# Graph attention, first layer: softmax denominators as separate bfloat16 products of three parts, and moved clears and lookups

### Which function is being tuned?

```python
feat = (x @ W).reshape(n_nodes, H, D)
el = jnp.einsum('nhd,hd->nh', feat, attn_l)
er = jnp.einsum('nhd,hd->nh', feat, attn_r)
e = jax.nn.leaky_relu(el[src] + er[dst], NEG_SLOPE)
m = jax.ops.segment_max(e, dst, num_segments=n_nodes)
ex = jnp.exp(e - m[dst])
denom = jax.ops.segment_sum(ex, dst, num_segments=n_nodes)
alpha = ex / denom[dst]
out = jax.ops.segment_sum(alpha[:, :, None] * feat[src], dst, num_segments=n_nodes)
return out.reshape(n_nodes, H * D)
```

### What was edited?

- The ones leave the feature rows, which now have 512 columns; the DRAM table, the gathers, the multiplication and the staging tile shrink with them. The clear of the ones in the staging tile goes.
- A slot's products are now two float32 matmuls of 512 columns (before: four of 260) and two bfloat16 matmuls of 24 columns. The 24 columns are the 8 exponentials in three bfloat16 parts that add up to the float32 value. The bfloat16 one-hots are the upper halves of the float32 one-hots, read with a stride.
- VectorE makes the three parts every four slots: three operations of 64 elements a partition beside the copy that was there. The addition to the accumulator has 536 columns instead of 520. At the end the three sums are added.
- GpSimd clears its part of the accumulator ahead of its gathers instead of after the first twenty. VectorE's clear of its own part moves from before the slots into slot 2.
- Four lookups of the second half, instead of nine, stand ahead of the slots; two of them are read in pauses in which VectorE waited. The others are spread one every 1.75 slots instead of every 1.85.
- A load of a small mask tile is issued somewhat later, and three small tiles are placed elsewhere.

```diff
-W1 = 520
+W1 = 512
+WA = W1 + 24
...
-        t2 = dram("t2", [NP, 520])
+        t2 = dram("t2", [NP, W1])
...
+        ohs = oh[:, :, :, :].rearrange("p a b c -> p (a b c)").bitcast(BF16)[:, 1::2].rearrange("p (a b c) -> p a b c", a=4, b=2)
...
+        ex3 = a4[:, 544:928].rearrange("p (q k z h) -> p q k z h", q=8, k=2, z=3)
+        ex3b = a4[:, 544:928].bitcast(BF16)[:, 1::2].rearrange("p (q k z h) -> p q k z h", q=8, k=2, z=3)
+        exb = a4[:, 928:1056].rearrange("p (q w) -> p q w", q=8)
+        exbb = a4[:, 928:1056].bitcast(BF16)[:, 1::2].rearrange("p (q w) -> p q w", q=8)
+        oht = a4[:, 1056:1312].rearrange("p (k n) -> p k n", k=2)
...
-                for _ in largest(0, lambda: ()):
+                early = iter(AFTER[-1])
+                def one_more():
+                    found_b(next(early))
+                    yield
+                for _ in largest(0, one_more):
                     pass
-                e.wait_ge(*V.last())
-                e.memset(acc1[:, 0:3136], 0.0).then_inc(*V.inc("acc clear"))
+                for i in early:
+                    found_b(i)
...
-            for i in AFTER[-1]:
-                found_b(i)
...
-                d = acc1[:, bass.ds(b * W1, W1)].rearrange("p (u w) -> p u w", u=2)
-                e.tensor_tensor(d, d, pbig[RING["slot", s][0]].rearrange("p (u w) -> p u w", u=2)[:, :, 0:260], ALU.add).then_inc(head_add, 1)
+                d = acc1[:, bass.ds(b * WA, WA)]
+                e.tensor_tensor(d, d, pbig[RING["slot", s][0]][:, 0:WA], ALU.add).then_inc(head_add, 1)
...
-                    e.tensor_copy(exps_ps[:, s % 8:s % 8 + n, :], exb[:, s % 8:s % 8 + n, :]).then_inc(head_ex, 1)
+                    q0, q1 = s % 8, s % 8 + n
+                    ex = exb[:, q0:q1, :]
+                    parts = [ex3[:, q0:q1, :, z, :] for z in range(3)]
+                    by_head = lambda t: t.rearrange("p q (k h) -> p q k h", k=2)
+                    e.tensor_tensor(parts[1], by_head(ex), by_head(exbb[:, q0:q1, :]), ALU.subtract).then_inc(*V.inc("second parts"))
+                    e.tensor_copy(parts[0], by_head(ex)).then_inc(*V.inc())
+                    e.tensor_copy(exps_ps[:, q0:q1, :], ex).then_inc(head_ex, 1)
+                    e.wait_ge(*V("second parts"))
+                    e.tensor_tensor(parts[2], parts[1], ex3b[:, q0:q1, :, 1, :], ALU.subtract).then_inc(*V.inc(("parts of ex", s // 4)))
+                    e.wait_ge(*V.last())
                     e.wait_ge(head_ex, s // 4 + 1)
+                if s == 2:
+                    e.memset(acc1[:, 0:3136], 0.0).then_inc(*V.inc("acc clear"))
...
-            AFTER.setdefault(-1 if i_ < LOOKS_A + 9 else int((i_ - LOOKS_A - 9) * 1.85), []).append(i_)
+            AFTER.setdefault(-1 if i_ < LOOKS_A + 4 else int((i_ - LOOKS_A - 4) * 1.75), []).append(i_)
...
-                for u in range(2):
-                    for k in range(2):
-                        t = e.matmul(pbig[b][:, 512 * u:512 * u + 260], oh[:, so, k, :], hrows[2 * r + k][:, 260 * u:260 * (u + 1)],
-                                     start=(k == 0), stop=(k == 1))
+                if so == 0:
+                    e.wait_ge(*V("parts of ex", s // 4))
+                for k in range(2):
+                    e.matmul(pbig[b][:, 0:W1], oh[:, so, k, :], hrows[2 * r + k], start=(k == 0), stop=(k == 1))
+                for k in range(2):
+                    t = e.matmul(pbig[b][:, W1:WA], ohs[:, so, k, :], ex3b[:, s % 8, k, :, :].rearrange("p z h -> p (z h)"),
+                                 start=(k == 0), stop=(k == 1))
                 t.then_inc(head_mm, 1)
...
+            e.memset(acc1[:, 3136:6400], 0.0).then_inc(pool_clear, 1)
+            e.wait_ge(*V("leaky", 0))
+            e.memset(acc1[:, 6400:], 0.0).then_inc(pool_clear, 1)
             e.wait_ge(*V("cin", 0))
             for s in range(NR):
                 gather_heads(s)
-            e.memset(acc1[:, 3136:6400], 0.0).then_inc(pool_clear, 1)
-            e.wait_ge(*V("leaky", 0))
-            e.memset(acc1[:, 6400:], 0.0).then_inc(pool_clear, 1)
             for s in range(NR, NS):
                 gather_heads(s)
```

More of the change, by code:

```diff
@@ L194, in program @@
         mt_d = dram("mt_d", [NHEX, P, HX])
-        a0 = sb("a0", [P, 13000])
+        a0 = sb("a0", [P, NB * WA])
         a1 = sb("a1", [P, NB, D])
@@ L199, in program @@
         a3 = sb("a3", [P, 6400])
-        a4 = sb("a4", [P, 2080])
+        a4 = sb("a4", [P, 2048])
         a5 = sb("a5", [P, 1792])
@@ L233, in program @@
         oh = sb("oh", [P, 4, 2, P])
-        oht = sb("oht", [P, 2, P])
-        exb = sb("exb", [P, 8, 16])
         yt = sb("yt", [P, 2, 512])
@@ L338, in program @@
         obo = a1f[:, TB * D + 2560:TB * D + 3840].bitcast(F8).rearrange("p (u n) -> p u n", u=2)
-        staged = a4[:, 0:2080].rearrange("p (u n) -> p u n", n=520)
+        staged = a4[:, 0:4 * W1].rearrange("p (u n) -> p u n", n=W1)
+        ex3 = a4[:, 544:928].rearrange("p (q k z h) -> p q k z h", q=8, k=2, z=3)
[3 more added lines that the diff above has]
+        oht = a4[:, 1056:1312].rearrange("p (k n) -> p k n", k=2)
         hpair = [a3[:, 2 * W1 * i:2 * W1 * (i + 1)] for i in range(6)] + [wts[:, 2 * W1 * i:2 * W1 * (i + 1)] for i in range(4)]
@@ L345, in program @@
         acc1 = a0[:, :]
-        a13 = acc1.rearrange("p (b h w) -> p b h w", h=8, w=65)
+        a13 = acc1.rearrange("p (b w) -> p b w", w=WA)
         etmp = a3[:, 0:4096].rearrange("p (u n) -> p u n", n=512)
@@ L782, in vector @@
             e.memset(obb[:, :, 16 * P:GW], 0.0).then_inc(*V.inc("obb"))
-            e.memset(staged.rearrange("p u (h w) -> p (u h) w", w=65)[:, :, 64:65], 1.0).then_inc(*V.inc("stage ones"))
             def ends_of_nodes():
@@ L1166, in vector @@
                         e.wait_ge(ex_in[(s + i) % 8], 16 * (s // 8 + 1))
-                    e.tensor_copy(exps_ps[:, s % 8:s % 8 + n, :], exb[:, s % 8:s % 8 + n, :]).then_inc(head_ex, 1)
+                    q0, q1 = s % 8, s % 8 + n
[8 more added lines that the diff above has]
+                    e.wait_ge(*V.last())
                     e.wait_ge(head_ex, s // 4 + 1)
+                if s == 2:
+                    e.memset(acc1[:, 0:3136], 0.0).then_inc(*V.inc("acc clear"))
                 bv = hpair[r].rearrange("p (h d) -> p h d", h=16)
-                e.tensor_tensor(bv, bv, col(exps_ps[:, s % 8, :], 65), ALU.mult).then_inc(head_mul, 1)
+                e.tensor_tensor(bv, bv, col(exps_ps[:, s % 8, :], 64), ALU.mult).then_inc(head_mul, 1)
                 if s >= 2:
@@ L1180, in vector @@
             e.wait_ge(head_add, NS)
-            e.tensor_scalar(den[:, :, :], a13[:, :, :, 64], 1e-30, None, ALU.max).then_inc(*V.inc())
+            den3 = a13[:, :, W1:WA].rearrange("p b (z h) -> p b z h", z=3)
+            e.tensor_tensor(den[:, :, :], den3[:, :, 0], den3[:, :, 1], ALU.add).then_inc(*V.inc())
+            e.wait_ge(*V.last())
+            e.tensor_tensor(den[:, :, :], den[:, :, :], den3[:, :, 2], ALU.add).then_inc(*V.inc())
+            e.wait_ge(*V.last())
+            e.tensor_scalar(den[:, :, :], den[:, :, :], 1e-30, None, ALU.max).then_inc(*V.inc())
             e.wait_ge(*V.last())
@@ L1186, in vector @@
                 u = 2 * (b % 4)
-                blk = a13[:, b, :, 0:64]
+                blk = a13[:, b, 0:W1].rearrange("p (h d) -> p h d", h=8)
                 o, xx = (etmp[:, u + i, :].rearrange("p (h d) -> p h d", h=8) for i in range(2))
@@ L1334, in scalar @@
                             elif o == 0:
-                                e.wait_ge(*V("stage ones"))
-                            e.activation(staged[:, u, :].rearrange("p (h w) -> p h w", w=65)[:, :, 0:64],
-                                         bank(7).rearrange("p (h w) -> p h w", w=64), ACT.Copy).then_inc(act_keep, 1)
+                                e.wait_ge(*V("obb"))
+                            e.activation(staged[:, u, :], bank(7), ACT.Copy).then_inc(act_keep, 1)
                     if number == 1:
@@ L2036, in sync @@
                 e.wait_ge(st_out[u], 16 * len(range(u, NB, 4)))
-            e.dma_start(msmall, mt_d[NHEX - 1, :, :]).then_inc(msmall_in, 16)
             def mpiece_load(q):
@@ L2049, in sync @@
                 one_hots_back(1, g)
+            e.dma_start(msmall, mt_d[NHEX - 1, :, :]).then_inc(msmall_in, 16)
             e.wait_ge(*V("look", 1))
```

### What does the profiler show before the change?

How to read it: one execution, slowest core, us unless ns; L and a number is a source line. 1 busy time by engine, 2 the same in 40 slices (tenths; PEclk the granted TensorE clock), 3 DMA queues, 4 the chain that set the end, 5 groups by cost and what they waited for, 6 DMA issues and landing times.

```text
span 3002.4 us, 51543 instructions
## 1 busy us (share of the span) xinstructions
PE 2581.0 (86%) x18059; PEld 1930.6 (64%) x18059; DVE 2345.1 (78%) x3121; ACT 1279.4 (43%) x3089; POOL 1010.1 (34%) x1235
## 2 busy tenths in 40 slices
PE   4777777899989999889499999787777777978999
PEld 2666666444445555589488888665555555767888
DVE  7999999688533444488799999987777777787776
ACT  7888888011000111200155555465555554404443
POOL 3000000011210222300577777777777775001100
PEclk8999999999989999999799999999999999959999
DMA  5444444643447778322488888677787876163453
GB/s 146 176 177 176 176 177 176 209 134 123 149 126 270 253 261 260 108 99 58 132 234 229 233 227 228 176 223 217 218 217 217 217 218 190 33 185 109 150 162 102
DMA packets 311101, 538.20 MB, mean 179 GB/s; under 512 B 108482, under 2 KB 213460, under 8 KB 310596
## 3 DMA queue, kind: packets, MB, share of 16 engines
q1 hardware_dynamic: 241700, 309.63, 31.4%
q0 software_dynamic: 69152, 225.28, 26.2%
HBM read 420.89 MB, written 115.11 MB: 179 GB/s over the span
## 4 chain that ended last, share of the span: by engine, by line
PE 63%; DVE 25%; issue 4%; ACT 3%; DMA 3%; POOL 1%; SPq 0%; DVEq 0%; ACTq 0%; POOLq 0%
PE ps L1715 26%; PE ps L1496 15%; PE ps L1703 9%; DVE a L586 9%; PE ps L1632 6%; DVE a L581 4%; DVE a L582 3%; PE ps L1400 3%; PE ps L1630 2%; DVE a L830 2%; PE ps L1522 1%; DVE a L621 1%; DVE a L856 1%; ACT oht L1365 1%; DMA a<-ot_d 1%
## 5 line engine op out<-in xcount | busy, mean ns | idle before, releaser
L1824 POOL DMA_INDIRECT a<-t,mid x502 | 490.6, 977 | 331.9 <-DVE cin L940 167.5
L1496 PE MATMUL ps<-a 128*128 128x512 f32 x1200 | 554.6, 602 | 13.3 <-DVE a L763 13.3
L1715 PE MATMUL ps<-a,oh 128*128 128x260 f32 x2008 | 488.8, 391 | 88.1 <-issue 47.7
L1365 ACT ACTIVATE oht<-iota,mid 128x128 f32<-128x128 f32 x830 | 333.3, 402 | 447.2 <-PE ps L1715 403.8
L1715 PEld LDWEIGHTS ps<-a,oh 128*128 128x128 f32 x2008 | 367.4, 191 | 189.9 <-issue 87.9
L1463 PE MATMUL ps<-a 128*128 128x200 bf16 x1568 | 320.0, 255 | 108.5 <-issue 50.0
L1715 PE MATMUL ps<-wts,oh 128*128 128x260 f32 x1312 | 322.1, 394 | 53.9 <-ACT oh L1367 27.2
L1496 PEld LDWEIGHTS ps<-a 128*128 128x128 f32 x1200 | 218.7, 192 | 220.9 <-issue 215.0
L1170 DVE TENSOR_TENSOR a<-a,ps 128x1040 f32<-128x1040 f32 x251 | 309.6, 1234 | 61.9 <-DMA a<-t,mid 59.7
L1824 POOL DMA_INDIRECT wts<-t,mid x328 | 311.5, 950 | 109.1 <-issue 94.8
L1774 POOL TENSOR_SCALAR rstd<-mv 128x1 f32<-128x1 f32 x75 | 30.2, 403 | 915.4 <-DVE mv L473 913.2
(11 more groups left out here) (327 smaller groups left out, 3912.6 us busy)
## 6 DMA issues: line engine op xcount, KB each, us to landing
a<-at_d SPq DMA_DIRECT2D x60, 1280.0 KB, 6.1
at_d<-a SPq DMA_DIRECT2D x49, 800.0 KB, 3.3
mt_d<-a SPq DMA_DIRECT2D x49, 800.0 KB, 4.9
a<-mt_d SPq DMA_DIRECT2D x30, 1280.0 KB, 6.2
a<-trlo_d SPq DMA_DIRECT2D x49, 512.0 KB
ot_d<-a SPq DMA_DIRECT2D x49, 320.0 KB, 5.9
a<-ot_d SPq DMA_DIRECT2D x49, 256.0 KB, 3.5
a<-t,mid POOLq DMA_INDIRECT x502, 3.8
```

Of the source, the lines that this page charges most:

```text
L1365: e.activation(oht[:, k, :], iota[:, :], ACT.Abs, bias=ndl[:, k, s:s + 1]).then_inc(*own.inc())
L1496: m = e.matmul(acc[f].rearrange("p (x d) -> p x d", x=8), X[:, hi, P * f:P * (f + 1)], a, start=(hi == 0), stop=end, skip_group_check=True)
L1715: t = e.matmul(pbig[b][:, 512 * u:512 * u + 260], oh[:, so, k, :], hrows[2 * r + k][:, 260 * u:260 * (u + 1)], start=(k == 0), stop=(k == 1))
L1824: e.indirect_dma_start(out=hrows[2 * r + k], out_offset=None, in_=t2, in_offset=bass.IndirectOffsetOnAxis(ap=srci[:, k, s:s + 1], axis=0)) ...
```

### What were the times without the change?

| | before |
|---|---|
| median of 3 runs | 3007.2 us (3004.95 to 3007.82) |
| profiled execution | 3004.29 us, span 3002.4 us |
| PE busy | 2581.0 us (86%) |
| DVE busy | 2345.1 us (78%) |
| ACT busy | 1279.4 us (43%) |
| POOL busy | 1010.1 us (34%) |
| L1715, the products of the slots, in the chain that ended last | 26% |
| L1824, the gathers of the feature rows | 830 of about 0.95 to 0.98 us |

### What was predicted before the run?

TensorE was taken to bound the slots with lookups (1487 to 1910 us), the gathers from 2000 us on. Terms -7 +10 +7 +5 +2.7, less for overlapping waits, gave +13 us: 3020 us, range 2999 to 3036.

### Did it help?

| | before | after |
|---|---|---|
| median of 10 runs | 3007.5 us | 3017.2 us |
| lowest, highest | 3004.95, 3009.74 us | 3012.48, 3020.54 us |
| span of the profiled execution | 3002.4 us | 3015.2 us |
| PE busy | 2581.0 us | 2588.3 us |
| PEld busy | 1930.6 us | 1662.7 us |

What follows compares the result with a forecast made beforehand.

Steps and rivals of the forecast that it cites:

- the products: 163 slots with lookups: a slot takes TensorE 1.79 to 1.88 us, 0.06 more, for +10 us.
- The lookups: Slots with lookups: five more lookups among them add 5 x 1.39 = +7 us.
- The start: First slot: freed of clears and lookups, it waits for the exponentials and begins at about 1478.5 us, -7 us.
- VectorE's clear in slot 2: Among the slots: VectorE's moved clear gives 2.7 us back into them, +2.7 us.
- VectorE's small operations: Three every fourth slot: about 0.15 us more a slot, +5 us where VectorE's second-half steps set the pace.
- That the loss isn't made up behind TensorE's stretch: After the slots with lookups, where gathers bind: what the gathers lose earlier isn't made up later.
- waits that overlap: Whole sum: the terms come to rather less where waits overlap, giving +13 us.
- The way to the other side: Small products hide entirely: a slot costs 1.72 us, winning 7 us over 163 slots; early start stays whole; 2999 us.

### Why was the prediction right in direction and size, and where its terms missed?

The prediction expected 3020 us, between 2999 and 3036, against 3007.2 us before. The change made the kernel 9.7 us slower (3007.5 to 3017.2 us, ratio 1.0031, 1.0022 to 1.0041). Slots 0 to 162 have lookups between them and are paced by TensorE, which is busy for 419 of 423 us there. Two parts of the change give TensorE more to do in this stretch, the new products and five more lookups, and only one part gains, the earlier start. Each part was run by itself or left out. "Products" stands for the new products with their narrower rows and VectorE's parts of the exponentials (and the later load of the small mask tile); "clears" for both clears moved, with early lookups read in VectorE's pauses:

| what was changed against the kernel before | time | step |
|---|---|---|
| nothing | 3007.5 us | |
| clears moved | 3000.7 us | -6.9 |
| clears and lookups moved | 3006.6 us | +5.9 |
| clears and lookups moved, products (the change) | 3017.2 us | +10.6 |
| clears moved, products | 3011.4 us | |
| products | 3017.5 us | |

The products cost nearly the same wherever they are added: 9.8 us on the kernel before, 10.7 on the one with the clears and 10.6 on the one with clears and lookups.

- **The main cause is the products.** The prediction put a slot at 1.79 to 1.88 us of TensorE instead of 1.765, +10 us over 163 slots. It measured 1.817 us, which is 0.052 x 163 = 8.5 us. The 1 to 2 us that the table's step has beyond this are as much as VectorE's operations gave when they were left out, and neither is resolved. With the 24-column products left out a slot took 1.73 us and the kernel 3006.0 us, 11.2 less than with them. So the wide products save 0.035 us a slot, for the most part as they stream 1024 float32 columns instead of 1040 (1.5% of 1.765 is 0.027), and the small ones cost 0.087. Part of that is no product at all: a slot behind another slot takes 1.81 us for its float32 products, behind a lookup 1.74, so 0.07 us appear only where a float32 product follows the small ones. That their first weight load lies bare there is the likely reading. The trace supports it: this load starts only with the last small product, and in both cases the second float32 record starts 0.35 us after the load's end. No run changed it by itself. The Trainium skill ("TensorE: Matmul & The Clock Gate", section "Back-to-back issue gap") says that in a stream of weight loads and matmuls the spacing is set by both. The trace agrees as far as it goes: the pair of 24 columns costs 0.04 us in the chain where a lookup follows and 0.11 us where a float32 weight load does. The kernel before showed the same price in its convolution, in the row that follows the sixteen small products by which the prediction had sized its 0.07 us; further on the same four records took 1.72:

```profile
710.31 1.81 PE ps L1496 x4
```

- **The lookups.** The prediction charged 5 x 1.39 = 7 us for five more lookups among the slots. Moving them cost 5.9 us in the kernel with the clears moved, and moving them back in the changed kernel gave 5.8. The price is TensorE's time among the slots, where it has next to no gap, against none ahead of them: VectorE waited 11.73 us there for the exponentials with four lookups ahead, and still 4.5 us with nine.
- **The start.** The prediction took 7 us off. The clears moved alone gave 6.9 us in the median (interval about 4 to 10), but in the traces the lead was 5.9 us at slot 20 and 5.5 at slot 414, so part of the match is luck. The mechanism was right: GpSimd's clear of 5.61 us had held the first slot. The instant was late: it was put at 1478.5 us, 2.5 us after the first load's issue, and it was 1480.08 in the changed kernel, a gain of 5.35 us. VectorE needs four loads there, issued one after the other from 1474.29 to 1475.90 us, and went on 4.2 us after the last issue. Over the six kernels with the clears moved the instant lay between 1478.47 and 1480.83 us; why it varies was not tried.
- **VectorE's clear in slot 2** was charged with 2.7 us. This term failed. In the kernel with only the clears moved slot 0 came 4.9 us and slot 20 5.9 us earlier than before; nothing that lasted was paid for the clear, most of which ran while TensorE was at the first slot's products.
- **VectorE's small operations** were put at 0.15 us a slot and +5 us where VectorE sets the pace. This term was too large. They start 0.62 us before the multiplication of the slot where the single copy had started 0.25 us before it, so about 0.37 us every four slots, 0.09 a slot; the wider additions (706 for 690 ns) and the narrower multiplications (1217 for 1234 ns) cancel. Left out from slot 8 on, the operations gave 2.1 us in the median, which is within the uncertainty. In the profiled execution the stretch from slot 162 to 200 became 4 us shorter, to its length of before.
- **That the loss isn't made up behind TensorE's stretch** was nearly right: of 14.7 us at slot 200, 12.2 were left at slot 414.

The prediction's terms add up to +17.7 us. It took 4.7 off for waits that overlap, without a row for it, and came to +13; the measured loss is 9.7. By parts, the start with its clear was put at -4.3 and came to -6.9, the lookups at +7 and +5.9, the products with VectorE's operations at +15 and +10.6. So the forecast came as near as it did because a discount that no row gave stood in for terms that were too large: the clear that cost nothing, and VectorE's operations.

The way to the other side, small products that hide entirely, would have needed 0.087 us a slot to vanish. With them left out the kernel took 3006.0 us and not the 2999 that the prediction gave for that case. Against the kernel with clears and lookups moved and the old products (3006.6 us), slots 0 to 162 took 3.8 us less, but slot 0 was added 2.0 us later, and slots 162 to 200, where VectorE sets the pace, took 3.3 us more.

### What carries over to other kernels?

Where one engine is busy for 419 of 423 us, count its own time per unit of work, small products and what follows them too: here 0.05 us in 1.8 decided. A third less time in weight loads did not help, and the narrower rows gave back 0.035 us of the 0.087 that the small products cost. Before a piece of work is moved, look at what the engine waits for at either place; five lookups were free in a wait of 11.7 us for a DMA and cost 5.9 us among the slots. A change of several parts should be timed part by part: here the kernel with the clears alone was 6.9 us faster than the kernel before.

### What did the runs show of the hardware beyond the expected?

Gathers of 128 rows cost GpSimd the same whether a row has 2080 or 2048 bytes: 0.95 us each and 0.30 us between them in both kernels. Some take longer, most of them beside VectorE's operations of 391 elements on the maxima (L945): in the kernel before the gathers at 1943.29 and 1948.39 us took 3.55 and 3.56 us. But four gathers that overlap these operations took 0.95 to 1.04 us, and two at 1460.43 and 1905.87 us took 2.34 and 1.79 us beside none of them. The cause was not tried.

The weight loads of the bfloat16 upper halves, read with a stride of two elements out of the float32 one-hots, took 98 ns, as long as the lookups' unstrided float8 loads (97 ns) and half as long as the float32 ones (190 ns). The Trainium skill ("TensorE: Matmul & The Clock Gate", section "Weight-path perf modes — Fast Weight Load (FWL) and DoubleRow") has the fast weight load for 128 weights that aren't float32, with a column step of up to 1,024 elements; the trace agrees in that the stride cost nothing.
